# A decoder layer on eight cores: x and group 0's weights come first, and group 0 is projected ahead of the context

**Profiler page.** How to read it: one execution, slowest core, us unless ns; L and a number is a source line. 1 busy time by engine, 2 the same in 40 slices (tenths; PEclk the granted TensorE clock), 3 DMA queues, 4 the chain that set the end, 5 groups by cost and what they waited for, 6 DMA issues and landing times.

```text
span 122.8 us, 1844 instructions; the slowest of 8 cores (113.1 to 122.8 us)
## 1 busy us (share of the span) xinstructions
PE 115.3 (94%) x543; PEld 86.7 (71%) x543; DVE 90.2 (73%) x164; ACT 91.0 (74%) x285; POOL 59.6 (49%) x66
## 2 busy tenths in 40 slices
PE   6999999999999999999999999999999999999350
PEld 6763566588588688588688769875895888987220
DVE  0099684659969976959989978969759975737451
ACT  4027998697988998889998979779755896667401
POOL 6401978960493089594424072074723354069600
PEclk9999888888888888888888888888888888888755
DMA  2999462546793599931300000000000000000001
GB/s 76 199 292 321 161 234 111 179 101 105 182 304 131 228 366 331 356 132 53 120 0 0 0 0 5 0 0 0 0 3 0 0 0 0 5 3 0 0 0 43
DMA packets 3548, 12.41 MB, mean 101 GB/s; under 512 B 426, under 2 KB 594, under 8 KB 3410
## 3 DMA queue, kind: packets, MB, share of 16 engines
q1 hardware_dynamic: 3538, 12.29, 31.8%
HBM read 12.13 MB, written 0.16 MB: 100 GB/s over the span
## 4 chain that ended last, share of the span: by engine, by line
PE 85%; POOL 3%; POOLq 3%; DVE 3%; ACT 3%; issue 1%; DVEq 0%
PE PA L1385 16%; PE PC L1429 14%; PE PA L1490 14%; PE PD L1470 12%; PE PD L1453 6%; PE PB L1407 4%; PE PD L1350 3%; PE PA L1374 3%; POOL softplus L460 3%; POOLq L71 3%; PE PA L1362 3%; PE PB L1415 2%; PE PD L1465 2%; PE PB L1565 2%; PE PC L1355 2%; PE PD L1507 1%
## 5 line engine op out<-in xcount | busy, mean ns | idle before, releaser
L987 DVE TENSOR_TENSOR_SCAN st<-dA,dBu 128x1024 f32<-128x1024 f32 x8 | 19.2, 2395 | 0.1
L623 ACT ACTIVATE probs<-PC,nbias,rinv 128x256 f32<-128x256 f32 x32 | 17.7, 564 | 2.0 <-DVE nbias L951 1.2
L1429 PE MATMUL PC<-kT,qT 128*128 128x256 f32 x64 | 18.5, 440 | 0.0
L1490 PE MATMUL PA<-wo_sb,attnT 128*128 128x256 f32 x64 | 17.9, 437 | 0.0
L1429 PEld LDWEIGHTS PC<-kT,qT 128*128 128x128 f32 x64 | 13.8, 222 | 4.9 <-issue 2.5
L506 POOL TENSOR_TENSOR y_acc<-y_acc,prod 128x512 f32<-128x512 f32 x6 | 10.6, 1772 | 13.6 <-DVE prod L998 13.6
L496 POOL TENSOR_SCALAR probs<-probs,rsinv 128x256 f32<-128x256 f32 x24 | 12.1, 518 | 9.1 <-DVE rsinv L1101 9.1
L1470 PE MATMUL PD<-pT,qkv 128*128 128x512 f32 x28 | 15.9, 699 | 0.0
L1490 PEld LDWEIGHTS PA<-wo_sb,attnT 128*128 128x128 f32 x64 | 13.9, 223 | 2.8 <-issue 0.6
L562 ACT ACTIVATE square<-qkv 128x128 bf16<-128x128 f32 x48 | 14.2, 298 | 0.4 <-DVE qkv L904 0.2
L638 ACT ACTIVATE dA<-dt,A 128x255 f32<-128x255 f32 x32 | 13.9, 502 | 0.0
(11 more groups left out here) (170 smaller groups left out, 227.3 us busy)
## 6 DMA issues: line engine op xcount, KB each, us to landing
w_sb<-in_w_qkvT SPq DMA_DIRECT2D x7, 512.0 KB, 7.7
b_all<-b_scratch SPq DMA_DIRECT2D x4, 512.0 KB, 9.0
wo_sb<-in_w_oT SPq DMA_DIRECT2D x1, 2048.0 KB, 20.1
c_all<-c_scratch SPq DMA_DIRECT2D x4, 256.0 KB, 10.2
w_sb<-in_c_fc SPq DMA_DIRECT2D x2, 512.0 KB, 18.5
w_sb<-in_c_projT SPq DMA_DIRECT2D x2, 512.0 KB, 5.1
xw<-in_x_w_first SPq DMA_DIRECT2D x2, 384.0 KB, 5.9
par<-in_params_ctx SPq DMA_DIRECT2D x1, 322.5 KB, 3.4
```

The source lines that it names most:

```text
L623: last = nc.scalar.activation(probs[:, s % 2, t, j], PC[:, t, j * L:(j + 1) * L], ACT.Exp, bias=nbias[:, s % 2, k:k + 1], scale=rinv[:, s ...
L987: nc.vector.tensor_tensor_scan(st[:, :, :].rearrange("p n l -> p (n l)"), dA[:, k % 2].rearrange("p n l -> p (n l)"), dBu[:, k % 2].rearra ...
L1429: nc.tensor.matmul(PC[:, t, j * L:(j + 1) * L], qT[:, j * L + t * P:j * L + (t + 1) * P], kT[:, :], start=(j == 0), stop=False, skip_group ...
L1490: last = nc.tensor.matmul(PA[:, t, 0:HID], attnT[:, h, tokens], wo_sb[:, h], start=False, stop=(h == HEADS - 1), skip_group_check=True)
```

**Timings so far.**

| what | value |
|---|---|
| three runs | 124.36, 124.68, 125.63 us; median 124.68 us |
| the profiled execution | 124.57 us, span of its slowest core (core 5) 122.8 us |
| cores 2 to 5 | spans 121.8 to 122.8 us, mean granted TensorE clock 0.814 to 0.822 |
| cores 0, 1, 6, 7 | spans 113.1 to 113.9 us, clock 0.967 to 0.981 |
| busy on core 5 | TensorE 94%, VectorE 73%, ScalarE 74%, GpSimd 49% |
| core 5, TensorE busy | 3.80 of 3.80 us from 10.5 to 14.3 us, 5.70 of 5.70 from 14.3 to 20 us |
| core 5, granted clock | 1.00 to 12.0 us, 0.97 from 12.0 to 12.5 us, 0.81 from 12.5 us |
| loads, from issue to landing | parameters and context 322.5 KB in 3.4 us; x and first weights 2 x 384 KB, median 5.9 us |
| core 5, last TensorE work before the first layer norm ends at | 103.94 us |

**Task.**

```python
# x (4, 256, 256), ctx (4, 256, 128); 16 query heads, 8 key/value heads of 128
q, k, v = rms_norm(x @ Wq.T, q_norm_w), rms_norm(x @ Wk.T, k_norm_w), x @ Wv.T
scores  = where(mask, -inf, q @ k.T * 128 ** -0.5)
x       = layernorm(x + (softmax(scores) @ v) @ Wo.T)

c  = silu(causal_conv4(ctx @ in_proj_w.T) + conv_b)              # 256 channels
dt_low, B, C = split(c @ x_proj_w.T)                             # 8, 16, 16
dt = softplus(dt_low @ dt_proj_w.T + dt_proj_b)
state = state * exp(dt * -exp(A_log)) + (dt * c) * B             # along 256 steps
y  = (sum_n(state * C) + D * c) * silu(x)
x  = layernorm(x + y)

h  = quantized_relu2(x @ ternary(c_fc))
x  = layernorm(x + h @ ternary(c_proj).T)
```

**Change tried.** The loads of x with group 0's weights are issued ahead of the load of parameters and context. TensorE projects group 0 and then the context, with 20 and 10 warm-up matmuls in place of 30 and 12. The lists of ScalarE and VectorE are put into another order to go with it; no work is added or left out but the 12 warm-up matmuls.

```diff
-WARM_UP = (30, 12)
+WARM_UP = (20, 10)
         def _(sp):
-            sp.dma_start(par[:, :], params_ctx).then_inc(par_in, 16)
             for c in range(HC):
                 sp.dma_start(xw[:, c], x_w_first[c]).then_inc(first_in[c], 16)
+            sp.dma_start(par[:, :], params_ctx).then_inc(par_in, 16)
@@ scalar
-            high_xT()
             take_qkv(0)
             squares(0, 0)
             squares(0, 1)
             log_norms(0)
             inverse_norms(0)
+            high_xT()
+            take_qkv(1)
+            squares(1, 0)
+            take_qT(0)
             silu_decay()
             silu_log1p()
-            take_qkv(1)
+            squares(1, 1)
+            silu_sigmoid()
             exp_A()
-            squares(1, 0)
-            take_qT(0)
-            silu_sigmoid()
-            squares(1, 1)
             log_norms(1)
@@ vector
+            take_qkv(0)
             norm_weights()
             add_tap(0, 0)
             add_tap(1, 0)
             add_tap(0, 1)
             add_tap(0, 2)
+            take_k(0)
             add_tap(0, 3)
             add_tap(1, 1)
             add_tap(1, 2)
             add_tap(1, 3)
             silu_magnitude()
-            take_qkv(0)
+            take_kT(0)
+            take_qkv(1)
             low_xT()
-            take_k(0)
-            take_qkv(1)
             silu_exponent()
-            take_kT(0)
@@ tensor
             keep_warm(WARM_UP[0])
+            project_first()
             project_context()
             keep_warm(WARM_UP[1])
-            project_first()
             project(1, 0)
             project(1, 1)
```

**Predicted.** The prediction took TensorE's gapless work on the slowest core, at clock 0.81, as the bound: 124.68 us, plus 1.9 us of idling, less 0.2 us of waiting for GpSimd's low weights, gives 126.4 us, range 125.2 to 127.4 us.

**Effect.** New time over old: 0.973, so faster.

With the change the kernel takes 121.55 us (120.97 to 121.82, four executions), beside 125.0 us (124.36 to 125.63) for the kernel before: a ratio of 0.973, 95% interval 0.967 to 0.980. That is faster by 2.7%, where 126.4 us and slower was forecast. The executions of the kernel before were not all made beside the change; the one beside it took 125.32 us. Some executions of these kernels run slower, with one or a few cores late at a lower clock; ratios leave such executions out, and where cores at a lower clock are the subject, every execution is listed.

What follows compares the result with a forecast made beforehand.

Steps and rivals of the forecast that it cites:

- The base: TensorE on the slowest core: work without a gap until 103.94 us at clock 0.81, so stalls add to 124.68 us.
- The strongest way out: Throttled cores: TensorE's gap lets them be granted 0.83 instead of 0.814 over 90 us, giving back 1.8 us, 124.6 us.
- The gap: TensorE ahead of group 2's projection: idles for kT 0.47, copy 0.69, low x 0.68, handovers about 0.1: 1.9 us.
- The later convolution: VectorE: the convolution starts some 3 us later, but u, row maxima and exponentials should just meet their readers; nothing added.
- The start: First projections: the early slow stretch falls on group 0, the context runs faster, x lands little later: 0, give or take 0.4 us.
- The rest: After the later convolution: u, row maxima and exponentials should just meet their readers; no time added.

Runs made afterwards that it cites:

- the new start alone: The change, but high x first on ScalarE and low x behind VectorE's first copy, as in the kernel before: ratios to it 1.015, 1.028 and 1.022.
- The warm-up experiment: 36 first warm-up matmuls in place of 20, ratios to the kernel before: 1.013 in the new start alone, 1.035 in the whole change.

**Why the prediction was wrong.**

**The main cause.** The change adds work to no list and takes only 12 warm-up matmuls away; it is slower by itself, and it gained because cores of the kernel before ran at a lower clock and its own didn't. A core is called held here when its granted clock was about 0.81 nearly to the end. Where no core was held, the change took 121.75 us and the kernel before 116.52 us, 5.2 us less, a ratio of 1.044 (1.038 to 1.050). Where the two were first compared, the kernel before had, in its profiled execution, cores 2 to 5 at 0.81 from about 12.5 us to about 116 us; it took 125.0 us (124.36 to 125.63), and the change 121.55 us with every core at 0.945 or more. The hold was worth about 8.5 us of the kernel before (125.0 less 116.52; inside the profiled execution held cores took 121.8 to 122.8 us and the others 113.1 to 113.9 us), the change costs about 5, and the difference is the gain.

**The base: TensorE's work on the slowest core runs at 0.81, so a stall adds to the end.** This is the step that failed. The sum took the clock of the kernel before for a given that the changed kernel would have, too; it was a state that the kernel before was in there, and the change wasn't. All the terms below were added to 124.68 us, and the base was the wrong one: without the hold it was 115.75 to 117.28 us on four chips. A sign that it was a state stood in the profile before: four cores ran the same program at 0.967 to 0.981, in some 9 us less.

**The strongest way out: the gap lets the throttled cores be granted more, 0.83 in place of 0.814.** Right in that the clock rose, and far too small: cores 2 to 5 had 0.957 to 0.973. That it was the gap isn't shown. With a longer warm-up (36 matmuls in place of 20) the whole change, gap included, still had cores 0 and 1 held in one of six executions, at 127.87 us. Of the beginning it was shown that it matters: the new start without the gap had held cores in 7 of 14 executions with 36 warm-up matmuls and in 0 of 14 with 20.

**The gap: TensorE must idle 1.9 us ahead of group 2's projection, for kT (k, scaled and transposed), a copy and the low part of x on VectorE.** The chain was right, the size was not: 3.07 us on core 0. The forecast had kT start when the transposes of k end. They ended at 16.86 us, but VectorE was in the convolution until 16.97 us and in the first piece of silu until about 18.2 us, so kT started at 18.16 us. These 1.30 us are what the sum lacked; the 1.77 us from there are close to its 1.9. The later convolution was mentioned and its length never added: eight steps of about 0.49 us with the scaling of k between them. Then there was a cost that the sum lacked: behind the gap the clock stood at 0.50 for about 3.4 us, and records of 0.39 us took 0.63 us, 0.9 us in all on core 0. With the low part of x made late, so that TensorE idled 2.82 us on core 0, and all else as before, the kernel took 121.34 us beside 117.28 us, a ratio of 1.037 (1.030 to 1.043), and on another chip 1.047.

**The start: it hardly changes, 0 give or take 0.4 us.** It costs. With the new start alone the ratio was 1.015 (1.010 to 1.020), 1.028 and 1.022 on three chips, 1.8 to 3.0 us. The prediction saw that half the rate would fall on the projection of group 0 in place of the context, but not for how long: group 1's projection started 2.2 us later on core 0, and on the other cores from 0.2 us earlier to 2.6 us later. TensorE idled 1.52 us on core 0 between its warm-up and the landing of x, and then the projection took 6.47 us, where it took 3.65 us on core 5 before. With 36 warm-up matmuls there was no idle time and the projection took 4.46 us; the ratio fell from 1.022 (1.017 to 1.026) to 1.013 (1.007 to 1.018) on one chip, so about 1 us of the start's cost is this, though the intervals touch. On core 0 of the new start alone on the third chip another part is seen: the projection of group 1 was only 0.16 us late, but TensorE idled 1.29 us for kT, which stood behind convolution and silu in VectorE's list, and 0.71 us for ScalarE's exponentials. The span was 1.5 us longer.

**The rest: u, row maxima and exponentials should just meet their readers.** They did in the whole change: on core 0 the first product with u came 5.8 us later than before, as much as the projection ahead of it, and the span was 5.8 us longer. With the new start alone the exponentials didn't.

Either part alone costs (1.015 to 1.028 for the start, 1.037 and 1.047 for a gap of like length), and together they cost less than their sum, 1.044, measured on another chip. The traces fit this: the late kT delays the scores in the new start alone and is part of the gap in the whole change, so it is paid once. No run isolates it.

**What stays open.** The kernel before took 124.36 to 125.63 us in the four executions of its first comparison with the change, and no core of it was held in 36 executions on the four chips of the experiments, 115.46 to 120.79 us. No experiment met the hold of the kernel before again, and whether it came from the chip, or from something else that differed then, isn't known. So the main cause, that the change is quicker only against held cores, is shown, and which of its parts keeps cores free where the kernel before is held is not; that it does so at all rests on its four executions of the first comparison. The warm-up experiment speaks for the start; it doesn't exclude that the gap helps.

The Trainium skill, TensorE: Matmul & The Clock Gate, Part 1, tells of a peak-current limiter that takes a whole die to 13/16 of the clock when three of its cores run dense matmuls, and holds it while the load lasts. The level agrees with the 0.81 here (13/16 is 0.8125). That the whole die goes together doesn't: two cores of each die were held and the other two had 0.967 or more, and the longer warm-up held single pairs. Nor did it always last: with the new start alone core 0 had 0.81 from 44.2 to 49.9 us and 1.00 from 50 us, with TensorE busy throughout the first and for 30.37 of the next 31 us.

**What to carry to other kernels.**

When cores that run the same program show two clocks, find out first whether the lower one is a fixed cost or a state, by running the kernel before again on other chips; a gain or loss of some per cent may be nothing else. To cost a change to an engine's order, count all that stands ahead of the moved instruction in that engine's list. To cost a gap of 3 us in TensorE's work, add the stretch at half clock behind it. A time gained by avoiding a clock state isn't a gain of the kernel's structure: here the reordered kernel lost 4.4% where the state was absent.

**What the runs showed of the hardware.**

- The clock of 0.81 came in pairs of neighbouring cores (2 and 3, 4 and 5, 6 and 7, 0 and 1), and with the new start and 36 warm-up matmuls the pairs differed from execution to execution on one chip: 6, 7, then 2, 3, 6, 7, then 2, 3, then 0 to 3 and 6, 7.
- It can last nearly the whole execution (spans of 122.4 to 125.1 us, where the other cores of the same executions had 113.6 to 116.4 us) or a few microseconds: with the new start alone core 0 was at 0.86, 0.81 and 0.94 from 16 to 22 us, and at 1.00 in the next 8 us. From 44.2 to 49.9 us cores 0 and 1 were at 0.81 and the other six at 1.00.
- Sixteen more warm-up matmuls of 128 columns (36 in place of 20), with less idle time ahead of the first projection, brought the hold about in 7 of 14 executions. Those took 124.55 to 126.9 us, the other seven 116.75 to 119.55 us.
- After idle stretches of 2.76 to 3.67 us ahead of group 2's projection six cores of the change went to half clock, core 0 for 3.4 us; cores 1 and 5 idled 2.73 and 2.40 us and stayed at 1.00, at spans of 115.4 and 115.3 us in place of 117.2 to 119.7 us.
- At the start of an execution the clock column had 1.00 while TensorE ran at half the rate: on core 0 of the change eight records of 512 columns took 6.47 us from 4.81 us on, and 3.65 us from 12.55 us on. There the spacing of the records tells the rate, not the column.
